# A recommender network's chunks: two turns and one copy placed elsewhere, and GpSimd's gathers told to wait on other semaphores

## The chip, the cores and the metric

One core of one Trainium2 chip runs the kernel. The metric is device time in microseconds (us) of one execution; where a kernel ran several times, the median is given. Each core has a matrix engine (TensorE, PE in the rows, its weight loads PEld), a vector engine (VectorE, DVE), an activation engine (ScalarE, ACT), GpSimd (POOL) and a queue engine (SyncE, SP).

## What is computed

A recommender model in float32 for 512 samples. A bottom network turns 13 dense numbers into a vector of 128. From 26 tables one row of 128 numbers each is fetched by the sample's indices. All 27 vectors are multiplied with each other in pairs, and a top network of five layers follows. Cut to what matters:

```python
bot_out = mlp(dense_x, [bw0, bw1, bw2])                       # 13 -> 512 -> 256 -> 128
gathered = stack([emb[t][sparse_x[:, t]] for t in range(26)]) # 26 rows of 128 a sample
features = concatenate([bot_out[:, None, :], gathered], 1)    # 27 x 128
Z = einsum('bnd,bmd->bnm', features, features)
x = concatenate([bot_out, Z[:, LI, LJ]], 1)                   # 128 + 351
return mlp(x, [tw0, tw1, tw2, tw3, tw4])                      # 479 -> 1024 -> 1024 -> 512 -> 256 -> 1
```

`mlp` multiplies, adds a bias and takes the larger of the result and zero in each layer.

## The kernel before

The 512 samples are four chunks of 128, and each chunk has two halves of 64. The kernel is written out engine by engine: each engine has its own list of instructions, which it runs in that order, and semaphores tie the lists together.

**GpSimd** issues 104 indirect gathers (L420), 26 for each chunk, 13 for each half. One gather fetches two tables' rows for 64 samples into `rows[:, i, :]`, of which there are 26, one set for all chunks. The 13 gathers of a half make four lots of 4, 4, 4 and 1, and each lot has its own semaphore. A gather for the next chunk may overwrite a lot when TensorE has turned it (`s_ft`, in `gather_lot`, L414). On top of this stands a second set of waits, `fill_pace` and `chunk_pace` (L352 to L405), which ties single gathers to the progress of the other engines. From the 37th gather on `chunk_pace(c, i)` counts i from 0 to 25 for each chunk c that TensorE works on: i = 0 to 15 fetch the last 16 gathers of chunk c + 1, i = 16 to 25 the first 10 of chunk c + 2. So i = 11 to 14 are the third lot of the second half of chunk c + 1, and i = 15 is its last lot. Chunk 2 has only i = 0 to 15, and chunk 3 has none.

**TensorE** works through `chunk(c)` (L980 to L1037). Layers 0, 1 and 2 of chunk c are cut into products of three matmuls (`product`, L797); between them stand the steps for the next chunk: `turn_lot(c + 1, h, j)` (L763) transposes a gathered lot into PSUM, and `dots_of(c + 1, h)` (L781) forms the pair products of a half. Before `dots_of`, the four lots of the half must be copied from PSUM to `featT`: lots 0 and 2 by ScalarE (L444, semaphore `s_fa`), lots 1 and 3 by VectorE (L607, `s_fd`). `dots_of` counts `s_z` up by one for each half. ScalarE and VectorE then copy the products out (L451, L452, L621, L622), SyncE writes them to a scratch area in device memory and reads them back as `pairs` in another layout (L293 to L313), and the next chunk's layer 0 starts from these.

After layer 0 and layer 1, TensorE turns each half of the result (`turn`, L875, `s_t`), ScalarE rounds it to its high half (`split_hi`, L457, `s_yh`), and VectorE computes the low half (`split_lo`, L651, `s_yl`). The counts `s_l[0]`, `s_l[1]` and so on say that a layer's half is summed up.

Of the kernel before, what the change touches and what calls it, by code (L numbers as in the profile page):

```python
# [29 lines left out]
HALVES = 2  # L30
# [70 lines left out]
def rec_kernel(nc, x_turned, sparse, emb, bw, small, w0_bot, w0_pairs, w1, w2, w3_in, top_rows, scratch, out):  # L101
    with ExitStack() as ctx:
# [234 lines left out]
        @block.gpsimd  # L337
        def _(pool):

            for t in range(PER_GATHER):  # L340
                pool.iota(index_base[t * HALF:(t + 1) * HALF], pattern=[[0, CHUNKS * HALVES], [PER_GATHER * VOCAB, GATHERS]],
                          base=t * VOCAB, channel_multiplier=0).then_inc(s_base, 1)
            pool.wait_ge(s_base, PER_GATHER)
            pool.memset(ident[:], 0.0).then_inc(s_ident0, 1)
            pool.wait_ge(s_ident0, 1)
            pool.affine_select(out=ident[:], in_=ident[:], compare_op=ALU.not_equal, fill=1.0, base=0,
                               pattern=[[-1, P]], channel_multiplier=1).then_inc(s_ident, 1)
            table = emb.rearrange("t v d -> (t v) d")

            def fill_pace(g):  # L352

                if g == 14:
                    pool.wait_ge(s_wb, 6)
                if g == 16:
                    pool.wait_ge(s_h1, B1 // P)
                if g == 18:
                    pool.wait_ge(s_ft, LOTS)
                if g == 20:  # L360
                    pool.wait_ge(s_z, 1)
                if g == 24:
                    pool.wait_ge(s_ft, LOTS + 1)
                if g == 26:
                    pool.wait_ge(s_ft, LOTS + 2)
                if g == 29:
                    pool.wait_ge(s_ft, 2 * LOTS)
                if g == 31:
                    pool.wait_ge(s_z, 2)

            def chunk_pace(c, i):

                lots = HALVES * LOTS * (c + 1)
                if c == 0 and i == 1:
                    pool.wait_ge(s_ft, lots + 1)
                if c > 0 and i == 0:
                    pool.wait_ge(s_l[2], 2 * c - 1)
                if c > 0 and i == 1:
                    pool.wait_ge(s_l[2], 2 * c)
                if i == 3:  # L380
                    pool.wait_ge(s_l[0], 2 * c + 1)
                if c > 0 and i == 5:
                    pool.wait_ge(s_l[3], c)
                if i == 6:
                    pool.wait_ge(s_t[0], 2 * c + 1)
                if i == 8:
                    pool.wait_ge(s_t[0], 2 * c + 2)
                if i == 10:
                    pool.wait_ge(s_ft, lots + 2)
                if i == 12:  # L390
                    pool.wait_ge(s_ft, lots + LOTS)
                if i == 15:
                    pool.wait_ge(s_z, 2 * c + 3)
                if i == 17:
                    pool.wait_ge(s_l[1], 2 * c + 1)
                if i == 18:
                    pool.wait_ge(s_ft, lots + LOTS + 2)
                if i == 19:
                    pool.wait_ge(s_ft, lots + 2 * LOTS)
                if i == 21:  # L400
                    pool.wait_ge(s_l[1], 2 * c + 2)
                if i == 22:
                    pool.wait_ge(s_z, 2 * c + 4)
                if i == 24:
                    pool.wait_ge(s_t[1], 2 * c + 2)  # L405

            def pace(g):

                if g < FIRST_PACED:
                    fill_pace(g)  # L410
                else:
                    chunk_pace((g - FIRST_PACED) // (HALVES * GATHERS), (g - FIRST_PACED) % (HALVES * GATHERS))

            def gather_lot(c, h, j):  # L414

                after(pool, s_ft, HALVES * LOTS * (c - 1) + LOTS * h + j + 1)
                for g in range(LOT * j, LOT * j + lot_size(j)):
                    i = h * GATHERS + g
                    pace(c * HALVES * GATHERS + i)
                    pool.indirect_dma_start(  # L420
                        rows[:, i, :], None, table,
                        bass.IndirectOffsetOnAxis(ap=index[:, c, i:i + 1], axis=0)).then_inc(s_gather[LOTS * h + j], 16)

            for c in range(CHUNKS):
                for h in range(HALVES):
                    pool.wait_ge(s_index, min(HALVES * c + h, 2) + 1)
                    for j in range(LOTS):
                        gather_lot(c, h, j)

        @block.scalar  # L430
        def _(act):
# [92 lines left out]
            def chunk(c):  # L524
                end = c == CHUNKS - 1
                pairs_hi(c, 0)
                pairs_hi(c, 1)
                if c > 0:
                    layer2_out(c - 1, 1)
                pairs_hi(c, 2)  # L530
                if c == 0:
                    feature_lot(1, 0, 0)
                split_hi(0, c, 0)
                if c > 0:
                    layer4_out(c - 1)
                    if not end:
                        feature_lot(c + 1, 0, 0)
                split_hi(0, c, 1)
                if c == 0:
                    weight_hi(UPPER)  # L540
                    act.wait_ge(s_w3, 16)
                    nc.scalar.copy(w3h[:], w3r[:]).then_inc(s_w3h, 1)
                if not end:
                    feature_lot(c + 1, 0, 2)
                    if c == 0:
                        weight_hi(UPPER + 1)
                    dots_out(c + 1, 0)
                    if c == 0:
                        weight_hi(UPPER + 2)
                    feature_lot(c + 1, 1, 0)  # L550
                    if c == 0:
                        weight_hi(UPPER + 3)
                    feature_lot(c + 1, 1, 2)
                split_hi(1, c, 0)
                if not end:
                    dots_out(c + 1, 1)
                split_hi(1, c, 1)
                layer2_out(c, 0)
# [195 lines left out]
        def _(pe):  # L754
# [225 lines left out]
            def chunk(c):  # L980
                end = c == CHUNKS - 1
                layer0(c, 0, 0)
                if c > 0:
                    turn2(c - 1, 1)
                layer0(c, 0, 1)
                layer0(c, 0, 2, end=True)
                if c > 0:
                    layer3(c - 1)
                layer0(c, 1, 0)
                layer0(c, 1, 1)  # L990
                turn(0, c, 0)
                if c > 0:
                    layer4(c - 1)
                layer0(c, 1, 2, end=True)
                layer1(c, 0, 0, hi_ready(0, c, 0))
                layer1(c, 0, 1)
                turn(0, c, 1)
                layer1(c, 0, 2)
                if not end:
                    if c > 0:  # L1000
                        turn_lot(c + 1, 0, 0)
                    turn_lot(c + 1, 0, 1)
                layer1(c, 0, 3)
                layer1(c, 1, 0)
                layer1(c, 1, 1)
                layer1(c, 1, 2)
                if not end:
                    turn_lot(c + 1, 0, 2)
                    turn_lot(c + 1, 0, 3)
                layer1(c, 1, 3)  # L1010
                layer1(c, 0, 4, hi_ready(0, c, 1))
                layer1(c, 0, 5)
                if not end:
                    dots_of(c + 1, 0)
                layer1(c, 0, 6)
                layer1(c, 0, 7)
                layer1(c, 1, 4)
                if not end:
                    turn_lot(c + 1, 1, 0)
                    turn_lot(c + 1, 1, 1)  # L1020
                layer1(c, 1, 5)
                turn(1, c, 0)
                if not end:
                    turn_lot(c + 1, 1, 2)
                    turn_lot(c + 1, 1, 3)
                layer1(c, 1, 6)
                layer1(c, 1, 7)
                if not end:
                    dots_of(c + 1, 1)
                layer2(c, 0, range(0, 2), hi_ready(1, c, 0))  # L1030
                turn(1, c, 1)
                layer2(c, 0, range(2, 4))
                layer2(c, 1, range(0, 4))
                layer2(c, 0, range(4, 8), hi_ready(1, c, 1))
                layer2(c, 1, range(4, 6))
                turn2(c, 0)
                layer2(c, 1, range(6, 8))  # L1037
# [43 lines left out]
```

## Time and profile before

| | |
|---|---|
| runs | 181.16, 181.80, 181.81 us, median 181.8 |
| the profiled execution | 183.31 us, its span 181.4 us |
| mean granted clock of TensorE | 0.972 of full speed |
| busy, of the span | TensorE 92%, its weight loads 71%, GpSimd 55%, VectorE 45%, ScalarE 37% |
| transfers | 19.91 MB, mean 110 GB/s |

The span is the part of the execution that the profile covers. A busy time alone doesn't say which engine is the bound. The chain that ended last is followed back from the last instruction, at each step to what released it; its shares say where the time of the end was spent. The waits say which engine stood still for whom, and the timelines show single instructions with their start, their duration and, in brackets, the idle time of their engine before them. The granted clock is 1.00 at 2.4 GHz and 0.50 at 1.2 GHz.

### The profile page before, as it was taken

Reading aid. Unit: us, or ns where it says so; the run is one execution under the profiler, and the core shown is the slowest. Engines: PE = TensorE matmul, PEld = TensorE weight load, DVE = VectorE, ACT = ScalarE, POOL = GpSimd, SP = SyncE. Lnnn points to the kernel's source line nnn. Section 1 sums busy time; section 2 is a strip of 40 time slices with the busy share of each in tenths; the row PEclk is TensorE's granted clock in tenths of the full one; section 3 lists DMA queues with packets and bytes.
Section 4 is the critical chain, followed back from the end, with each engine's and each line's share of the span. In section 5 each row is a group of like instructions: output and inputs, shape, how many; then the busy total and the mean of one; then the engine's idle time right before and its main releaser. Section 6 shows DMA issues by size and latency. Waiting matters only on the chain.

```text
span 181.4 us, 3287 instructions
## 1 busy us (share of the span) xinstructions
PE 166.1 (92%) x1340; PEld 128.2 (71%) x1340; DVE 82.1 (45%) x177; ACT 66.3 (37%) x103; POOL 100.2 (55%) x112
## 2 busy tenths in 40 slices
PE   2999999779099999899999999999998999999993
PEld 1435556448066888697878889977887897788892
DVE  3205498924117558773424346342424625411422
ACT  0576858535031547433024253111434412110201
POOL 4777777776766777777777777777771000000000
PEclk9999999978858999999999999999999999999999
DMA  3999973322498923343232254322213120000000
GB/s 91 372 311 387 388 260 94 77 50 50 104 263 304 378 65 92 69 102 72 50 61 52 51 109 83 89 47 59 56 46 72 23 49 10 0 4 0 0 0 0
DMA packets 10122, 19.91 MB, mean 110 GB/s; under 512 B 5638, under 2 KB 5770, under 8 KB 9980
## 3 DMA queue, kind: packets, MB, share of 16 engines
q1 hardware_dynamic: 6636, 12.89, 21.3%
q0 software_dynamic: 3328, 6.82, 16.9%
q8 instruction: 10, 0.16, 0.4%
q14 instruction: 4, 0.03, 0.1%
q10 hardware_dynamic: 144, 0.00, 0.0%
HBM read 18.26 MB, written 1.44 MB: 109 GB/s over the span
## 4 chain that ended last, share of the span: by engine, by line
PE 48%; POOL 26%; issue 11%; DMA 10%; DVE 2%; SPq 1%; ACT 1%; POOLq 0%; ACTq 0%; DVEq 0%
POOL rows L420 26%; PE acc L799 12%; PE acc L803 11%; PE acc L800 10%; DMA rows<-in_emb,index 6%; PE feat L781 4%; PE turned L875 3%; PE feat L763 2%; DMA pairs<-pair_scratch 2%; DMA pair_scratch<-dots 1%; DMA index_raw<-in_sparse 1%; PE turned L889 1%; PE feat L793 1%; PE turned L898 1%; PE turned L904 1%
## 5 line engine op out<-in xcount | busy, mean ns | idle before, releaser
L420 POOL DMA_INDIRECT rows<-in_emb,index x104 | 99.1, 953 | 35.7 <-issue 29.7
L799 PE MATMUL acc<-w1h,y_split 128*128 128x512 f32 x64 | 27.3, 427 | 0.0
L803 PE MATMUL acc<-w1h,y_split 128*128 128x512 f32 x64 | 25.6, 400 | 0.0
L444 ACT COPY featT<-feat 128x512 f32<-128x512 f32 x16 | 17.5, 1095 | 21.9 <-PE feat L763 21.8
L800 PE MATMUL acc<-w1l,y_split 128*128 128x512 f32 x64 | 25.1, 393 | 0.0
L457 ACT ACTIVATE y_split<-turned 128x512 fp32r<-128x512 f32 x16 | 9.8, 616 | 31.9 <-PE turned L875 31.9
L651 DVE SCALAR_TENSOR_TENSOR y_split<-turned,y_split 128x512 fp32r<-128x512 f32 x16 | 11.1, 692 | 22.9 <-ACT y_split L457 22.9
L799 PE MATMUL acc<-w2h,y_split 128*128 128x256 f32 x64 | 18.9, 295 | 0.0
L763 PE MATMUL feat<-ident,rows 128*128 128x128 f32 x104 | 15.2, 275 | 3.6 <-DMA rows<-in_emb,index 3.6
L803 PE MATMUL acc<-w2h,y_split 128*128 128x256 f32 x64 | 18.0, 282 | 0.0
L800 PE MATMUL acc<-w2l,y_split 128*128 128x256 f32 x64 | 17.9, 280 | 0.0
L763 PEld LDWEIGHTS feat<-ident,rows 128*128 128x128 f32 x104 | 12.2, 140 | 7.6 <-DMA rows<-in_emb,index 5.0
L799 PE MATMUL acc<-w0h,xh 117*128 117x512 f32 (+1 forms) x24 | 12.1, 505 | 5.0 <-ACT xh L464 4.8
L781 PEld LDWEIGHTS feat<-featT 128*59 128x59 f32 x448 | 13.3, 139 | 2.9 <-issue 2.1
L607 DVE COPY featT<-feat 128x512 f32<-128x512 f32 (+1 forms) x16 | 11.8, 736 | 7.5 <-PE feat L763 7.5
L803 PEld LDWEIGHTS acc<-w1h,y_split 128*128 128x128 f32 x64 | 12.0, 188 | 4.3 <-DVE y_split L651 1.7
L799 PEld LDWEIGHTS acc<-w1h,y_split 128*128 128x128 f32 x64 | 12.2, 190 | 3.1 <-ACT y_split L457 1.4
L781 PE MATMUL feat<-featT 128*59 128x54 f32 x448 | 14.2, 224 | 0.1
L800 PEld LDWEIGHTS acc<-w1l,y_split 128*128 128x128 f32 x64 | 12.1, 189 | 1.7
L621 DVE COPY dots<-feat 27x416 f32<-27x416 f32 x8 | 4.7, 587 | 17.1 <-PE feat L781 16.3
L799 PEld LDWEIGHTS acc<-w2h,y_split 128*128 128x128 f32 x64 | 12.0, 188 | 0.2
L800 PEld LDWEIGHTS acc<-w2l,y_split 128*128 128x128 f32 x64 | 12.0, 188 | 0.0
(103 smaller groups left out, 254.2 us busy)
## 6 DMA issues: line engine op xcount, KB each, us to landing
w1r<-in_w SPq DMA_DIRECT2D x8, 512.0 KB, 14.3
w2r<-in_w SPq DMA_DIRECT2D x4, 512.0 KB, 6.3
rows<-in_emb,index POOLq DMA_INDIRECT x104, 3.0
w0r<-in_w_pairs SPq DMA_DIRECT2D x3, 512.0 KB, 8.2
top<-in_top_rows SPq DMA_DIRECT2D x1, 1024.0 KB, 12.5
pair_scratch<-dots SPq DMA_DIRECT2D x8, 104.0 KB, 2.4
pair_scratch<-dots SPq DMA_DIRECT2D x8, 71.5 KB
v<-in_bw SPq DMA_DIRECT2D x1, 512.0 KB, 3.7
```

Of the source, the lines that this page charges most:

```text
L420: pool.indirect_dma_start(rows[:, i, :], None, table, bass.IndirectOffsetOnAxis(ap=index[:, c, i:i + 1], axis=0)).then_inc(s_gather[LOTS * ...
L444: nc.scalar.copy(*lot_out(h, j)).then_inc(s_fa, 1)
L457: nc.scalar.activation(yh[:, half, :], turned[half][:], ACT.Relu).then_inc(s_yh[layer], 1)
L607: nc.vector.tensor_copy(*lot_out(h, j)).then_inc(s_fd, 1)
L621: nc.vector.tensor_copy(*dot_quadrant(h, 2))
L651: nc.vector.scalar_tensor_tensor(out=yl[:, half, :], in0=turned[half][:], scalar=0.0, in1=yh[:, half, :].bitcast(F32), op0=ALU.max, op1=AL ...
L763: ins = nc.tensor.transpose(feat_bank(j)[:, i * P:(i + 1) * P], rows[:, h * GATHERS + LOT * j + i, :], ident[:])
L781: ins = nc.tensor.matmul(feat[QUAD * q:QUAD * q + PAIR_COLS, at:at + 2 * FEATS].rearrange("n (s m) -> n s m", s=2), samples.rearrange("d s ...
L799: nc.tensor.matmul(dst, ah, wh, start=first, stop=False)
L800: nc.tensor.matmul(dst, ah, wl, start=False, stop=False)
L803: return nc.tensor.matmul(dst, al, wh, start=False, stop=end)
L875: ins = nc.tensor.transpose(turned[half][:, i * P:(i + 1) * P], y_evac[:, half, i * P:(i + 1) * P], ident[:])
```

## The change

Three things are changed, for chunks 0 to 2 (the copy for 1 and 2 only).

In TensorE's list the turns of lots 2 and 3 of the next chunk's first half stand two products sooner.

In ScalarE's list the copy of lot 0 of the next chunk's first half stands behind the split of layer 0's second half instead of ahead of it.

In GpSimd's second set of waits, gather 6 waits for the low half of layer 0's first half (`s_yl`) instead of its turn (`s_t`). Gather 9 waits for the low half of the second half, where gather 8 waited for its turn. Gathers 12 and 19 wait for the copies of all four lots of a half (`s_fa` and `s_fd`) instead of the last lot's turn. The waits at gathers 10, 18 and 21 are taken out. The waits for the pair products (`s_z`) stand at gathers 13 and 20 instead of 15 and 22.

```diff
             def chunk_pace(c, i):
                 lots = HALVES * LOTS * (c + 1)
+                halves = 2 * HALVES * (c + 1)
...
                 if i == 6:
-                    pool.wait_ge(s_t[0], 2 * c + 1)
-                if i == 8:
-                    pool.wait_ge(s_t[0], 2 * c + 2)
-                if i == 10:
-                    pool.wait_ge(s_ft, lots + 2)
+                    pool.wait_ge(s_yl[0], 2 * c + 1)
+                if i == 9:
+                    pool.wait_ge(s_yl[0], 2 * c + 2)
                 if i == 12:
-                    pool.wait_ge(s_ft, lots + LOTS)
-                if i == 15:
+                    pool.wait_ge(s_fa, halves + 2)
+                    pool.wait_ge(s_fd, halves + 2)
+                if i == 13:
                     pool.wait_ge(s_z, 2 * c + 3)
                 if i == 17:
                     pool.wait_ge(s_l[1], 2 * c + 1)
-                if i == 18:
-                    pool.wait_ge(s_ft, lots + LOTS + 2)
                 if i == 19:
-                    pool.wait_ge(s_ft, lots + 2 * LOTS)
-                if i == 21:
-                    pool.wait_ge(s_l[1], 2 * c + 2)
-                if i == 22:
+                    pool.wait_ge(s_fa, halves + 4)
+                    pool.wait_ge(s_fd, halves + 4)
+                if i == 20:
                     pool.wait_ge(s_z, 2 * c + 4)
...
                 split_hi(0, c, 0)
                 if c > 0:
                     layer4_out(c - 1)
-                    if not end:
-                        feature_lot(c + 1, 0, 0)
                 split_hi(0, c, 1)
+                if c > 0 and not end:
+                    feature_lot(c + 1, 0, 0)
...
                 layer1(c, 0, 3)
                 layer1(c, 1, 0)
-                layer1(c, 1, 1)
-                layer1(c, 1, 2)
                 if not end:
                     turn_lot(c + 1, 0, 2)
                     turn_lot(c + 1, 0, 3)
+                layer1(c, 1, 1)
+                layer1(c, 1, 2)
                 layer1(c, 1, 3)
```

## Rows read from the trace of the kernel before

**Rows 1.** The page: busy time; granted clock in 40 slices; the chain by engine.

```profile
PE 166.1 (92%) x1340; PEld 128.2 (71%) x1340; DVE 82.1 (45%) x177; ACT 66.3 (37%) x103; POOL 100.2 (55%) x112
...
PEclk9999999978858999999999999999999999999999
...
PE 48%; POOL 26%; issue 11%; DMA 10%; DVE 2%; SPq 1%; ACT 1%; POOLq 0%; ACTq 0%; DVEq 0%
```

**Rows 2.** The waits of TensorE: for whom, us in total, times, longest.

```profile
PE acc L799 <- ACT xh L464: 4.8, 2, 4.4
PE feat L763 <- DMA rows<-in_emb,index: 3.6, 5, 1.5
...
```

**Rows 3.** Timeline of GpSimd: start, us, operation, idle time before and its releaser.

```profile
43.56 0.94 POOL L420 DMA_INDIRECT rows<-in_emb,index  x1 [1.05 <-PE feat L781]
...
55.18 1.08 POOL L420 DMA_INDIRECT rows<-in_emb,index  x1 [1.89 <-PE acc L803]
...
67.88 0.94 POOL L420 DMA_INDIRECT rows<-in_emb,index  x1 [0.30 <-issue]
...
70.38 0.94 POOL L420 DMA_INDIRECT rows<-in_emb,index  x1 [0.31 <-issue]
...
76.71 0.94 POOL L420 DMA_INDIRECT rows<-in_emb,index  x1 [0.30 <-issue]
...
100.53 0.94 POOL L420 DMA_INDIRECT rows<-in_emb,index  x1 [0.30 <-issue]
...
103.03 0.94 POOL L420 DMA_INDIRECT rows<-in_emb,index  x1 [0.30 <-issue]
...
133.39 0.94 POOL L420 DMA_INDIRECT rows<-in_emb,index  x1 [0.30 <-issue]
...
135.88 0.95 POOL L420 DMA_INDIRECT rows<-in_emb,index  x1 [0.30 <-issue]
```

**Rows 4.** Timeline of VectorE: first copies of pair products, and layer 0's first half.

```profile
43.33 0.59 DVE L621 COPY dots<-feat 27x416 f32<-27x416 f32 x1 [4.41 <-PE feat L781]
...
54.42 0.69 DVE L642 COPY y_evac<-acc 128x512 f32<-128x512 f32 x1 [1.41 <-PE acc L803]
...
68.48 0.58 DVE L621 COPY dots<-feat 27x416 f32<-27x416 f32 x1 [2.31 <-PE feat L781]
...
77.45 0.59 DVE L621 COPY dots<-feat 27x416 f32<-27x416 f32 x1 [1.29 <-PE feat L781]
...
102.25 0.58 DVE L621 COPY dots<-feat 27x416 f32<-27x416 f32 x1 [3.61 <-PE feat L781]
...
135.21 0.58 DVE L621 COPY dots<-feat 27x416 f32<-27x416 f32 x1 [3.61 <-PE feat L781]
```

**Rows 5.** Timeline of TensorE: the second half's lots 2 and 3.

```profile
72.45 0.60 PE L763 MATMUL feat<-ident,rows 128*128 128x128 f32 x4
73.71 0.33 PE L763 MATMUL feat<-ident,rows 128*128 128x128 f32 x1 [0.66 <-DMA rows<-in_emb,index]
...
106.23 0.71 PE L763 MATMUL feat<-ident,rows 128*128 128x128 f32 x5
...
140.30 0.33 PE L763 MATMUL feat<-ident,rows 128*128 128x128 f32 x1 [0.49 <-DMA rows<-in_emb,index]
```

**Rows 6.** Transfers: all gathers from start to landing, and the gather started at 114.26.

```profile
DMA to landing us min/median/max: 2.5/3.0/7.9
...
rows<-in_emb,index POOLq DMA_INDIRECT x1, 2.6
```

**Rows 7.** Timeline of SyncE's queue: the pairs of chunk 2's second half.

```profile
113.95 0.77 SPq L307 DMA_DIRECT2D pairs<-pair_scratch  x1
```

**Rows 8.** Timeline of ScalarE in chunk 1: the second split of layer 0.

```profile
95.34 0.65 ACT L457 ACTIVATE y_split<-turned 128x512 fp32r<-128x512 f32 x1
```

**Rows 9.** Stretches: us, busy time of PE, PEld, DVE, ACT, POOL, granted clock, DMA share, GB/s.

```profile
36.00:38.00 2.00, 0.66 (x4) 0.42 (x4) 0.91 (x2) 0.17 (x1) 1.39 (x3) 1.00 0.19 45
...
41.00:42.00 1.00, 1.00 (x26) 1.00 (x26) 0.00 (x0) 0.42 (x1) 0.69 (x2) 0.50 0.12 25
```

## The prediction

> **What bounds the kernel now.** I read the page first, for the shares of the engines and of the chain that ended last. TensorE is busy for 92% of the span; the chain runs on TensorE for 48%, on GpSimd for 26%, on transfers for 10% and through pauses marked issue for 11% [rows 1]. GpSimd holds more of that chain than any other engine beside TensorE, although it is busy for only 55% of the span: its gathers come one every 1.25 us without a break, as the two steps from gather 13 at 67.88 to gather 15 at 70.38 show (2.50 us) [rows 3], and most of the time between them is a fixed pause of 0.30.
>
> Next come the waits of TensorE [rows 2]. Two of its four lines touch this change. The longest, 4.8 us, is for the pairs' upper halves, almost all of it once, in the opening. The second, 3.6 us in five pieces, is for gathered rows. The other two lines are a weight load and the last layer's result. No line is a wait for a copied feature lot or for a split activation (y_split at L457 or L651): what ScalarE and VectorE do around the first half's turns is hidden as it stands.
>
> Last come the timelines, read side by side for one place that recurs in chunks 0, 1 and 2. I call T the moment at which VectorE begins to copy the first half's pair products (line 621), because that is the first row behind the end of `dots_of(c + 1, 0)`: 68.48, 102.25 and 135.21 [rows 4]. TensorE comes to the second half's third lot at 72.45 and 106.23 in the first two of them, 3.97 and 3.98 us after T (the third chunk repeats it), and without a wait would come to its last lot (a single gather, i = 15) 0.36 later [rows 5]. That gather starts at 70.38, 103.03 and 135.88 [rows 3]. In chunk 0 TensorE has to wait for it until 73.71, in chunk 2 until 140.30; in chunk 1 it is there just in time [rows 5]. So GpSimd has no slack at this place: a gather 15 that starts later moves TensorE and, as TensorE is full afterwards, the end.
>
> **The waits for pair products (the step that decides).** The wait on `s_z` is moved from gather 15 to gather 13, and from 22 to 20. At gather 15 it was free in chunks 0 and 1: T was 1.9 and 0.8 us before the gather, and in chunk 2 0.7 us before. Gather 13 starts at 67.88, 100.53 and 133.39 [rows 3], before T in all three. So GpSimd will now stand until T plus the time that a release takes. The nearest row is the same kind of wait in the opening: VectorE's copy begins at 43.33 and the gather held by the same count starts at 43.56, 0.23 later [rows 3, 4]. The other end is the wait for layer 0's first half: VectorE's copy at 54.42, the gather at 55.18, 0.76 later [rows 3, 4]. I take 0.23, since it is the same semaphore from the same instructions.
>
> Behind the waiting gather 13 stand gathers 14 and 15 in GpSimd's queue, with TensorE waiting for both. Gather 15 then starts at T + 0.23 + 2.50 = T + 2.73. From its start to TensorE's transpose it took 3.33 in chunk 0 (70.38 to 73.71) and 4.42 in chunk 2 [rows 3, 5]; the median of all gathers is 3.0 to landing, and one issued while a half's pairs were read back, at 114.26, landed in 2.6 [rows 6]. I keep chunk 0's own 3.33 there and take the median plus 0.05 for chunks 1 and 2; of the three gathers 15 only that one is far from the median, so I do not take its 4.42 over.
>
> Chunk 0: 68.48 + 0.23 + 2.50 + 3.33 = 74.54 instead of 73.71, **0.83 us**. Chunk 1: 102.25 + 0.23 + 2.50 + 3.05 = 108.03, where TensorE was ready at 106.59, **1.44 us**. Chunk 2: 135.21 + 0.23 + 2.50 + 3.05 = 140.99 instead of 140.30, **0.69 us**. The three add up, because each is counted from its own T, and T moves with TensorE: **2.96 us**. Part of each stall falls on the third lot, whose gather 14 lands near T + 4.5 while TensorE comes at T + 4.0. Chunk 3 has no gathers.
>
> Bounds: with a landing of 2.65 throughout the sum is 0.15 + 1.04 + 0.29 = 1.5 us; with 3.33 throughout and a release of 0.76 it is 1.36 + 2.25 + 1.50 = 5.1 us. Less than 1.5 would need landings nearer the shortest of all 104 gathers, 2.5 [rows 6].
>
> At this place the gathers newly overlap the first half's read-back of pairs. The row at hand is the gather at 114.26, issued 0.31 after the read-back began at 113.95, and it landed in 2.6 [rows 6, 7]. The Trainium skill (DMA: Bandwidth & Descriptors, section on queues, rings and completion order) says that a DMA engine takes turns between the queues that have work for it, packet by packet, which would stretch a gather beside a read-back. By that rule alone the 4.42 would be the better value for all three, and the sum 2.96 + 1.09 + 1.37 + 1.37 = 6.8 us; by the row it is the shorter one.
>
> **The second moved wait.** Gather 20 of chunk 0 starts at 76.71; the pair products of the second half are copied from 77.45 [rows 3, 4], so it is held to 77.68, some 1.0 us more. Gathers 20 to 25 and the next chunk's first ones run late by that. It costs nothing: they feed lots that TensorE turns more than 5 us after they land, and GpSimd comes to the next gather 13 before T + 0.23 again (100.53 + 0.83 + 0.97 = 102.33, against 102.25 + 0.83 + 0.23 = 103.31) and stands there anyway.
>
> **The waits for ScalarE's and VectorE's results.** Gathers 6 and 9 wait for the low halves of layer 0, gathers 12 and 19 for the copies of the four lots of a half; the waits at 10, 18 and 21 go. All of these results are there before the gather comes. In chunk 1 the latest one, the second split, ran at 95.34 on ScalarE [rows 8] and is pulled forward. Gathers 14 and 15 and all later ones lie behind these waits, so one that bound would cost its own length; by the rows none does. Cost nothing; the cover is GpSimd's own lateness.
>
> **The sooner turns and the moved copy.** The turns of the first half's lots 2 and 3 go two products forward. They are the same instructions, their gathers landed some 6 us before, and `dots_of` keeps its place, so T stays. ScalarE's copy of lot 0 now stands behind the second split, which had to wait for that copy's turn on TensorE and start at 95.34 [rows 8]. That frees the split and the low half behind it by about 2 us. TensorE waited for neither [rows 2]: no gain. What is queued behind the copy on ScalarE is the copy of lot 2, whose turn comes two products sooner, so `dots_of` gets it no later than before.
>
> **How this stands to the time.** The profiled execution took 183.31 us (span 181.4), 1.5 above the median of 181.8. As a difference the sum carries over: 183.31 + 2.96 = 186.3 for an execution of that kind, 181.8 + 2.96 = **184.8** for the median.
>
> **Rivals.**
>
> First, the clock falls. The stall becomes about 1.4 to 1.7 us in all three chunks, in two pieces. In the opening TensorE lost a similar amount: it was busy for 0.66 of the 2 us up to 38 and then ran at a granted clock of 0.50, which is 1.2 GHz, in the three windows of 1 us from 39 to 42, the last of which is shown [rows 9]. One such fall costs at least 3 x 0.5 = 1.5 us. Against it: chunk 0's present stall of 0.9 left the clock at full speed, as it is from the fourteenth slice on [rows 1], and the opening's idle time was larger, with the longest single wait for rows, 1.5, in it [rows 2]. One fall gives 186.3, two 187.8, three 189.3.
>
> Second, on the other side, the waits hold nothing. In an execution without the profiler TensorE may stand earlier against GpSimd than in this trace; the profiled one is 1.5 us longer than the median. It decides from the point where `dots_of(c + 1, 0)` ends 0.83 us earlier against gather 13 in chunk 0, 1.95 in chunk 1 and 2.05 in chunk 2 (T + 0.23 less the gather's start). Then every moved wait passes at once, GpSimd's pace sets both kernels, and the time stays at 181.8, at most 182.5. Against it: after the opening TensorE has few waits that could shrink [rows 2], and the points lie far off in two chunks of three.
>
> Third, a gain: gathers held back leave the transfers to the read-back, and TensorE's short waits for the pairs' upper halves after the opening, 0.4 us in all [rows 2], vanish. This gives 181.4 if the stalls do not come, and does not outweigh them if they do.
>
> **How the numbers follow.** Forecast 61% (183.3 to 186.9), clock 25% (186.3 to 189.3), nothing held 8%, gain and the rest 6%. The range 183.2 to 188.2 takes in the forecast's bounds and one fall, and leaves out the two small cases and most of the cases with two or three falls. About 0.5%, 0.9 us, is what a measurement of this kernel can tell from no change. The first two cases are slower by more than that, except for a small part: slower 0.88, same 0.08, faster 0.04.
>
> **What would show it.** Right: gather 13 of chunks 0, 1 and 2 with an idle time before it put down to the pair products of L781; gather 15 near T + 2.7; TensorE's wait for gathered rows up from 3.6 to some 6.5 us, at the last two lots of the second half; nothing changed at `dots_of`. Wrong: gather 13 running on at 1.25 us behind gather 12, or landings under 2.5 us, or a lower granted clock behind the stalls.

## The result, and the profile after

The changed kernel takes 183.96 us (median of its executions, 182.72 to 185.56); the kernel before, timed beside it, 182.13. The ratio is 1.0106 with an interval of 1.0076 to 1.0137, so it is slower by some 1.9 us. The profiled execution went from 183.31 to 184.79 us, its span from 181.4 to 182.9. The ratios here and below leave out every execution over 1.5% above the fastest of its kernel, which trims a kernel with more executions harder (of the 23 of the kernel before beside e9 to e12 it leaves out 11); for the experiments the median of all executions therefore stands beside them.

On the page, TensorE's and GpSimd's busy times are as before, the granted clock is low in the opening only, and GpSimd's share of the chain that ended last fell from 26% to 19% [rows 1]:

```profile
PE 166.5 (91%) x1340; PEld 128.2 (70%) x1340; DVE 82.2 (45%) x177; ACT 66.6 (36%) x103; POOL 100.2 (55%) x112
...
PEclk9999999978858999999999999999999999999999
...
PE 58%; POOL 19%; DMA 11%; issue 9%; DVE 2%; ACT 1%; POOLq 1%; DVEq 0%; ACTq 0%; SPq 0%
```

So GpSimd waits where it ran. TensorE's waits in the changed kernel (for whom, us in total, times, longest) show what that costs; the gathered rows cost 1.6 us more than before, and the 0.4 us for the pairs' upper halves outside the opening is gone [rows 2]:

```profile
PE feat L761 <- DMA rows<-in_emb,index: 5.2, 7, 1.5
PE acc L797 <- ACT xh L462: 4.4, 1, 4.4
```

The timelines tell it place by place. GpSimd in the changed kernel: gathers 13, 15 and 20 of chunk 0, 13 and 15 of chunk 1, 13 and 15 of chunk 2 (start, us, idle time before and its releaser):

```profile
68.60 0.94 POOL L418 DMA_INDIRECT rows<-in_emb,index  x1 [1.23 <-PE feat L779]
...
71.10 1.10 POOL L418 DMA_INDIRECT rows<-in_emb,index  x1 [0.30 <-PE feat L761]
...
78.55 0.94 POOL L418 DMA_INDIRECT rows<-in_emb,index  x1 [1.28 <-PE feat L779]
...
102.72 0.94 POOL L418 DMA_INDIRECT rows<-in_emb,index  x1 [0.76 <-PE feat L779]
...
105.21 0.94 POOL L418 DMA_INDIRECT rows<-in_emb,index  x1 [0.30 <-PE feat L761]
...
136.56 0.94 POOL L418 DMA_INDIRECT rows<-in_emb,index  x1 [0.69 <-PE feat L779]
...
139.05 0.95 POOL L418 DMA_INDIRECT rows<-in_emb,index  x1 [0.30 <-PE feat L761]
```

Every gather 13 has an idle time put down to the pair products, where before all three had the fixed pause alone [rows 3]. VectorE's first copies of the pair products, the two halves of each chunk in turn, are the T of the prediction and its counterpart for the second half:

```profile
68.46 0.58 DVE L619 COPY dots<-feat 27x416 f32<-27x416 f32 x1 [2.83 <-PE feat L779]
...
77.91 0.59 DVE L619 COPY dots<-feat 27x416 f32<-27x416 f32 x1 [1.07 <-PE feat L779]
...
102.58 0.58 DVE L619 COPY dots<-feat 27x416 f32<-27x416 f32 x1 [4.98 <-PE feat L779]
...
111.79 0.59 DVE L619 COPY dots<-feat 27x416 f32<-27x416 f32 x1 [0.86 <-PE feat L779]
...
136.42 0.58 DVE L619 COPY dots<-feat 27x416 f32<-27x416 f32 x1 [4.97 <-PE feat L779]
...
145.19 0.59 DVE L619 COPY dots<-feat 27x416 f32<-27x416 f32 x1
```

Gather 13 starts 0.14 behind T in each chunk and gather 15 2.63 or 2.64 behind it. TensorE at the last two lots of the second half, in the changed kernel:

```profile
73.31 0.66 PE L761 MATMUL feat<-ident,rows 128*128 128x128 f32 x4 [0.69 <-DMA rows<-in_emb,index]
74.17 0.33 PE L761 MATMUL feat<-ident,rows 128*128 128x128 f32 x1 [0.20 <-DMA rows<-in_emb,index]
...
107.39 0.99 PE L761 MATMUL feat<-ident,rows 128*128 128x128 f32 x5 [0.67 <-DMA rows<-in_emb,index]
...
141.60 0.77 PE L761 MATMUL feat<-ident,rows 128*128 128x128 f32 x5 [1.03 <-DMA rows<-in_emb,index]
```

TensorE now waits at the third lot in all three chunks, where before it waited for no third lot there [rows 5]. In chunk 2 of the kernel before it came to that lot without idle time:

```profile
139.20 0.60 PE L763 MATMUL feat<-ident,rows 128*128 128x128 f32 x4
```

These six copies cut the time into stretches, named by the chunk whose pair products are copied, which is one more than the chunk that TensorE works on. **A stretch of the first kind** runs from a chunk's first copy to its second and has gather 15 in it. **A stretch of the second kind** runs from a second copy to the next chunk's first and has the read-back of pairs and layers 2 and 0 in it. The stretches are worked out from the rows above and their like:

| us | first kind, chunks 1, 2, 3 | second kind, 1 to 2, 2 to 3 | first copy of chunk 1 to the end |
|---|---|---|---|
| before | 8.97, 8.08, 8.37 | 24.80, 24.88 | 112.92 |
| after | 9.45, 9.21, 8.77 | 24.67, 24.63 | 114.44 |

The loss is 0.48 + 1.13 + 0.40 = 2.01 us in the first kind; the second kind gives back 0.13 + 0.25, the tail 0.11. The sum is 1.52, the difference of the two profiled executions (1.48) and somewhat less than the 1.9 of the ratio.

### The profile page after: what moved, and what is told of

It reads as the page before. It is cut to its first block, busy times and chain, and to the rows that moved or that the text cites. A ratio compares the mean times of both kernels' runs of the same rounds, so it can differ in the third digit from the quotient of the medians.

```text
span 182.9 us, 3291 instructions
## 1 busy us (share of the span) xinstructions
PE 166.5 (91%) x1340; PEld 128.2 (70%) x1340; DVE 82.2 (45%) x177; ACT 66.6 (36%) x103; POOL 100.2 (55%) x112
## 3 DMA queue, kind: packets, MB, share of 16 engines
HBM read 18.26 MB, written 1.44 MB: 108 GB/s over the span
## 4 chain that ended last, share of the span: by engine, by line
PE 58%; POOL 19%; DMA 11%; issue 9%; DVE 2%; ACT 1%; POOLq 1%; DVEq 0%; ACTq 0%; SPq 0%
POOL rows L418 19%; PE acc L797 15%; PE acc L801 13%; PE acc L798 13%; DMA rows<-in_emb,index 7%; PE feat L779 4%; PE turned L873 3%; PE feat L761 3%; DMA pairs<-pair_scratch 1%; DMA pair_scratch<-dots 1%; PE turned L887 1%; DMA index_raw<-in_sparse 1%; PE turned L895 1%; PE turned L902 1%; PE turned L896 1%
```

## The experiments

All edits are to one of the two kernels. The summary first, then one by one; the last column is the trace's time from the first copy of chunk 1 to the end, which leaves out the opening.

| | ratio to before | interval | medians, this / before | to the end |
|---|---|---|---|---|
| e1: changed, pair waits at 15, 22 | 1.0012 | 0.996 to 1.0063 | 183.09 / 182.28 | 113.38 |
| e2: before, pair waits at 13, 20 | 1.0144 | 1.0082 to 1.0207 | 183.71 / 182.28 | 114.23 |
| e3: changed, pair waits at 13, 22 | 1.0172 | 1.0112 to 1.0231 | 184.27 / 182.28 | 114.42 |
| e4: changed, pair waits at 15, 20 | 1.0128 | 1.0077 to 1.0179 | 183.52 / 182.28 | 113.77 |
| e5: changed, pair waits at 11, 20 | 1.094 | 1.088 to 1.1001 | 199.09 / 182.8 | 129.14 |
| e6: before, gather 3 of chunk 0 free | 0.9994 | 0.9952 to 1.0037 | 181.76 / 182.8 | 112.37 |
| e7: before, no second set from 36 on | 0.9995 | 0.9954 to 1.0035 | 181.9 / 182.8 | 111.74 |
| e8: changed, pair waits at 14, 22 | 1.0133 | 1.0084 to 1.0181 | 183.94 / 182.8 | 113.27 |
| e9: the changed kernel again | 1.0101 | 1.0032 to 1.017 | 183.12 / 182.26 | 114.24 |
| e10: before, sooner turns and copy | 1.0141 | 1.0073 to 1.0209 | 183.5 / 182.26 | 113.99 |
| e11: e7, gather 20 of chunk 1 held | 1.0019 | 0.9972 to 1.0066 | 181.83 / 182.26 | 112.29 |
| e12: e7, gather 31 of the opening free | 0.9987 | 0.9944 to 1.0031 | 180.94 / 182.26 | 111.13 |

### The two waits for pair products, apart and together (e1 to e4)

e1 puts both back into their places in the changed kernel:

```diff
-                if i == 13:
+                if i == 15:
                     pool.wait_ge(s_z, 2 * c + 3)
...
-                if i == 20:
+                if i == 22:
                     pool.wait_ge(s_z, 2 * c + 4)
```

> The changed kernel with the waits for pair products put back to gathers 15 and 22. Theory A (these two waits are the whole loss): ratio to the kernel before 0.998 to 1.002, TensorE's wait for gathered rows back near 3.6 us, gather 13 of chunks 0 to 2 without idle time beyond the 0.30. Rival B (the waits for ScalarE's and VectorE's results or the sooner turns carry a part of the loss): 1.004 or more.

The ratio is 1.0012, TensorE's wait for gathered rows 3.9 us, and no gather 13 has more than its 0.30. The stretches of the first kind are 9.04, 8.29 and 8.64, together 0.55 us longer than before, where those of the changed kernel are 2.01 longer. So most of the loss goes with these waits. A rest of up to 0.6% can't be told from nothing by the interval; the trace keeps 0.46 us to the end and the median is 0.8 us above that of before, which is taken up at e10.

e2 moves only these two waits, in the kernel before:

```diff
-                if i == 15:
+                if i == 13:
                     pool.wait_ge(s_z, 2 * c + 3)
...
-                if i == 22:
+                if i == 20:
                     pool.wait_ge(s_z, 2 * c + 4)
```

> The kernel before with only the waits for pair products moved, to gathers 13 and 20. Theory A: the whole loss, 1.009 to 1.014, and the same idle times ahead of gathers 13 (about 1.2, 0.8 and 0.7 us) and 20. Rival B: 1.007 or less. Rival D (the sooner turns and the earlier split give something back that the changed kernel hides): above 1.014.

1.0144 lies just above theory A's range, on the side of rival D, and its interval takes in both. The stretches are 9.39, 9.22, 8.55 and 24.65, 24.64, within 0.3 us of those of the changed kernel. The two waits alone make the whole pattern.

e3 puts back only the second (20 to 22), e4 only the first (13 to 15), both in the changed kernel.

> The changed kernel with the second wait for pair products back at gather 22, the first one at 13. Theory A (the first wait alone decides, as GpSimd stands at the next gather 13 anyway): 1.009 to 1.014, no different from the changed kernel. Rival C (the wait at gather 20 carries part of the loss): 1.007 or less.

> The changed kernel with the first wait for pair products back at gather 15, the second one at 20. By theory A in its bare form the second wait costs nothing: 1.000. Worked out without the cover of the first: gather 20 is held 1 us, gather 15 of chunk 1 then starts near 104.0 and lands near 107.0 where TensorE is ready at 106.6, and chunk 2 loses a like amount: 1.002 to 1.006. Rival C: 1.006 or more.

With the first wait alone (e3) the time to the end is that of the changed kernel, 114.42 against 114.44: the second adds nothing to it. The ratio, 1.0172, is above theory A's range of 1.009 to 1.014, with an interval that reaches into it. Alone, the second wait does cost (e4). Gather 20 of chunk 0 stands for 1.22 us, the next gather 15 comes later, and the stretch of chunk 2 grows from 8.29 in e1 to 9.13. The like loss expected one chunk later did not come (8.56 against 8.64). GpSimd in e4, gather 20 of chunk 0 and gather 15 of chunk 1:

```profile
77.51 0.94 POOL L418 DMA_INDIRECT rows<-in_emb,index  x1 [1.22 <-PE feat L779]
...
103.72 0.94 POOL L418 DMA_INDIRECT rows<-in_emb,index  x1 [0.30 <-issue]
```

Gather 15 starts 2.18 behind its T (101.54) without any wait of its own, as GpSimd could not catch up in between. So the first wait covers the second, and the prediction's "costs nothing" held only under that cover. In time e4 came out at 1.0128, above the 1.002 to 1.006 expected and where rival C had it; its trace to the end is 0.39 above e1's, inside the range. Against rival C stands e3, where taking this wait away gives nothing back.

### How far the wait is moved (e5, e8)

e5 puts the first wait at gather 11, e8 at gather 14 (and the second back at 22).

```diff
-                if i == 13:
+                if i == 11:
                     pool.wait_ge(s_z, 2 * c + 3)
```

> The changed kernel with the first wait for pair products two gathers sooner still, at gather 11. Theory A (gather 15 lands a fixed time after the pair products and TensorE waits for it): two more gathers of 1.25 us behind the wait, so each stretch from the first half's pair products to the second half's grows from 9.45, 9.21 and 8.77 us to some 11.8, ratio to the kernel before 1.050 to 1.060. Rival E (the clock): stalls near 3.9 us bring the granted clock to 0.50 behind them, 1.5 us or more each, ratio 1.063 to 1.085. Rival F (the loss does not hang on this wait's place): 1.01.

1.094, above the ranges of theory A and of rival E, and more than two gathers explain. Waits of TensorE at the two lots in chunks 0 and 1 of e5:

```profile
76.09 0.66 PE L761 MATMUL feat<-ident,rows 128*128 128x128 f32 x4 [3.07 <-DMA rows<-in_emb,index]
77.45 0.47 PE L761 MATMUL feat<-ident,rows 128*128 128x128 f32 x1 [0.71 <-DMA rows<-in_emb,index]
...
116.15 0.66 PE L761 MATMUL feat<-ident,rows 128*128 128x128 f32 x4 [3.43 <-DMA rows<-in_emb,index]
117.08 0.33 PE L761 MATMUL feat<-ident,rows 128*128 128x128 f32 x1 [0.27 <-DMA rows<-in_emb,index]
```

And stretches of e5 behind the first of them (us; busy time of PE, PEld, DVE, ACT, POOL; granted clock; DMA share; GB/s):

```profile
74.00:76.00 2.00, 0.00 (x0) 0.00 (x0) 0.71 (x3) 0.00 (x0) 1.39 (x3) 1.00 0.36 70
76.00:78.00 2.00, 1.21 (x6) 0.97 (x7) 0.04 (x1) 1.22 (x2) 1.70 (x2) 0.68 0.39 78
...
82.00:83.00 1.00, 1.00 (x26) 1.00 (x24) 0.00 (x0) 0.00 (x0) 0.00 (x0) 0.50 0.00 0
83.00:84.00 1.00, 1.00 (x20) 0.94 (x17) 0.07 (x1) 0.09 (x1) 0.00 (x0) 0.72 0.00 0
84.00:86.00 2.00, 2.00 (x19) 2.00 (x19) 1.96 (x5) 1.49 (x3) 1.12 (x2) 1.00 0.07 16
```

TensorE stood for over 3 us and then ran at 0.50, which is 1.2 GHz, for five windows of 1 us (78 to 83, the last is shown). The pair products took 3.37 us there instead of 1.94. The stretches of the first kind are 15.07, 13.77 and 12.81, together 14.2 us longer than in the changed kernel. Gather 11 starts 0.64 behind T, where gather 13 started 0.14 behind, and with the two more gathers behind it gather 15 starts 5.62 to 5.64 behind T instead of 2.63 or 2.64. So both theory A and the rival of the clock have a part here: 9.0 us are the later start of gather 15, 3.0 in each chunk. The other 5.2 (2.6, 1.6 and 1.0) came behind that start, with the low clock. In the changed kernel TensorE's single waits at these lots are 0.2 to 1.0 us, and its granted clock stayed at full speed behind them.

> The changed kernel with the waits for pair products at gathers 14 and 22. Theory A: gather 15 starts 1.4 us after the pair products and lands 4.4 us after them, when TensorE is just ready (4.33): 0.998 to 1.003. A loss that goes with the place gather by gather without a threshold would give 1.005.

Here theory A's number missed: 1.0133, not 1.00, and medians 1.1 us apart. In e8 gather 15 of chunk 1 starts at 103.49, 1.38 behind T (102.11) as expected, but it lands 3.2 us later, in chunk 2 3.9, not the 3.0 expected. A gather in this place is thus a slow one, which the last section takes up. To the end the trace is 0.35 us longer than before: 0.26 and 0.27 are lost in the stretches of chunks 2 and 3 and 0.34 in those of the second kind, 0.49 is won in chunk 1. That is less than the time shows; the rest of e8's loss is not explained.

### GpSimd's slack (e6, e7, e12)

e6 frees gather 3 of chunk 0, e7 drops the second set of waits from gather 36 on, and e12 drops that of gather 31 in the opening as well:

```diff
-                if i == 3:
+                if c > 0 and i == 3:
                     pool.wait_ge(s_l[0], 2 * c + 1)
```

```diff
                 if g < FIRST_PACED:
                     fill_pace(g)
-                else:
-                    chunk_pace((g - FIRST_PACED) // (HALVES * GATHERS), (g - FIRST_PACED) % (HALVES * GATHERS))
```

```diff
-                if g == 31:
-                    pool.wait_ge(s_z, 2)
```

> The kernel before without the wait of gather 3 in chunk 0, on which GpSimd stood 1.6 us longer than its pause. Theory A (GpSimd has no slack at gather 15): the stalls of 0.9 us in chunk 0 and 0.75 in chunk 2 shrink to nearly nothing, ratio 0.991 to 0.996; the stretches from first to second pair products near 8.1 us in all three chunks. Rival G (the gather in its new place takes transfer time from the weights and the pairs of the opening): layer 0 of chunk 0 ends later and the ratio is 1.00 or more.

> The kernel before without any of the second set of waits from gather 36 on; the waits that keep a gather from overwriting rows stay. Theory A: as without the wait of gather 3, 0.991 to 0.996, since no other of these waits held GpSimd in the kernel before. Rival H (a pace holds transfers off the pairs' read-back): stretches from the second half's pair products to the next first half's grow, 0.998 or more.

> The kernel without the second set of waits from gather 36 on and without the wait of gather 31 in the opening, on which GpSimd stood 1.05 us. Theory A (TensorE no longer waits at gather 15 once that gather starts near the pair products): nothing more to gain there, 0.990 to 0.999 as without the waits from gather 36 on. Rival G (a gather in the opening's transfers delays the pairs of chunk 0): layer 0 of chunk 0 starts later than 49.8 us and the ratio is above 1.

The stretches of the first kind answer as theory A has it, but for one: 8.31, 8.08, 8.41 in e6, then 8.29, 8.11, 7.95 in e7 and 8.31, 8.11, 7.62 in e12, against 8.97, 8.08 and 8.37 before. The one is chunk 3 in e6, where gather 15 still starts 0.65 behind T. An earlier gather 15 removes TensorE's stall, and behind the opening e7 and e12 are 1.2 and 1.8 us shorter by the trace. TensorE's waits in e12:

```profile
PE acc L795 <- ACT xh L460: 4.7, 2, 4.6
...
PE feat L759 <- DMA rows<-in_emb,index: 2.5, 3, 1.5
```

In time theory A's 0.991 to 0.996 was missed in e6 and e7. In the ratio none of the three is clear of 1: the intervals of e6, e7 and e12 reach from 0.994 to 1.004. Rival H foresaw such a ratio for e7, but its longer stretches of the second kind are there by 0.10 us only (24.71 and 25.07). The medians are 1.0, 0.9 and 1.3 us lower. e12 is the fastest version found, with a median of 180.94 against 182.26, but by its interval it is not shown to beat the kernel before. e12's layer 0 of chunk 0 starts at 49.84, 0.14 later than before (49.70), and its ratio is not above 1, so the rival with the opening's transfers has little for it.

### The sooner turns alone, and the stretch that became shorter (e9 to e11)

> The changed kernel once more, beside the next three. Theory A: 1.007 to 1.014; the three stretches from first to second pair products together 2.0 us longer than before (25.4 us), the two stretches from second pair products to the next first ones together 0.4 us shorter than before (49.7 us). If the shortening was chance, these come out at 49.6 to 49.9.

1.0101. The stretches are 9.40, 9.24, 8.55 (together 1.8 longer than before) and 24.65, 24.65 (0.4 shorter): the pattern comes back.

e10 is the kernel before with the last two hunks of the change (the copy, the turns) and no change on GpSimd.

> The kernel before with only the sooner turns and the moved copy, every wait of GpSimd as before. Theory A (hidden before and after): 0.997 to 1.003, stretches from first to second pair products 8.1 to 9.1 us as before. Rival B (they cost or give something): a ratio off 1 by more than its interval.

Theory A's number missed again: 1.0141, with medians 1.2 us apart. Its trace shows no new wait at the turns. It has stretches of 9.06, 8.11 and 8.69, and of 25.34 and 25.00, and its 1.07 us over before lie mostly in two places that the turns do not touch: in the first of the second kind, where TensorE waits 0.71 us for the pairs' upper halves once, and in chunk 3, where it waits 0.81 us for gather 15 instead of 0.49. e1 and e8, the other kernels with the sooner turns and no pair wait at 13 or 20, have medians 0.8 and 1.1 above before as well, and 113.38 and 113.27 to the end. So the sooner turns may cost several tenths of a us by themselves; that it is they, and by which step, is not shown. With the waits at 13 in place nothing of it is left in the trace: e2 lacks the turns and e9 has them, and both take from the first copy of chunk 1 to the end 114.24 or 114.23 us.

e11 is e7 with one wait put back:

```diff
                 if g < FIRST_PACED:
                     fill_pace(g)
+                elif g == FIRST_PACED + HALVES * GATHERS + 20:
+                    pool.wait_ge(s_z, 6)
```

> The kernel without the second set of waits from gather 36 on, and with one wait put back: gather 20 of chunk 1 waits for the second half's pair products. Theory I (gathers held at that place leave the transfers to the scratch write and the read-back): the stretch from the second pair products of chunk 2 to the first ones of chunk 3 falls from 25.07 us, without that wait, to 24.65; the one from chunk 1 to chunk 2, which has no such wait, stays where it was. If the shortening came from elsewhere: 24.9 or more.

The stretch from chunk 2 to chunk 3 is 24.65, the one without the wait 24.95, as theory I has it. But the latter should have stayed at the 24.71 of e7, so an unheld stretch moves by 0.24 for other reasons. Over all the traces, the first stretch of the second kind is 24.64 to 24.67 in the five kernels that hold gather 20 of chunk 0 (after, e2, e4, e5, e9) and 24.61 to 25.34 in the nine that don't; for the second stretch, five of six that hold are at 24.63 to 24.65 (e5, at 25.04, is the sixth), and seven of eight that don't are at 24.80 to 25.12 (e12, at 24.56, is the eighth). Three of the seventeen unheld stretches (e1, e3 and e12) are thus as short as the held ones, and e3, which holds neither, has 0.27 of the 0.38. The scratch write behind these copies is no shorter in the changed kernel (2.38 us from its issue to the first read-back, 2.35 before), but the read-back's last part is: from its issue to ScalarE's rounding of it 2.31 us before (116.30 to 118.61) and at most 2.04 after (117.79 to 119.83). Holding gather 20 leaves out about one gather ahead of this, and TensorE's wait for the read-back mostly goes. That the held gather is the cause is likely by the counts, but not shown, and neither is how one gather would act on the read-back. The held gather costs as much on the other side: in e11 the held GpSimd brings gather 15 to 2.25 behind T, and the stretch of chunk 3 grows from 7.95 to 8.47.

## Why the prediction was right

The forecast was 184.8 for the median of 181.8 shown then, a difference of 2.96 us. Measured are 1.9 us by the ratio and 1.5 in the trace: slower, inside the range (181.8 x 1.0106 = 183.7), with a sum that was half as large again as it should have been. The 1.5 of the trace lies at the lower bound of the prediction's 1.5 to 5.1, and it got there by smaller stalls and by a gain that the sum did not have.

**The bound.** That GpSimd had no slack at gather 15 is shown by the traces from both sides: later gathers lengthen the stretch (e2, e3, e5), earlier ones shorten it (chunk 1 in e6, chunks 1 and 3 in e7 and e12). In time only the first side is clear of the scatter.

**The deciding step** is the first wait for pair products, as forecast (e3). Its terms were mis-sized. 0.83, 1.44 and 0.69 were predicted; the stretches grew by 0.48, 1.13 and 0.40. Each is some 0.3 too large for two reasons. The release took 0.14 us instead of the 0.23 of the opening. And gather 15 reached TensorE's transpose 3.07 after its start in chunk 0 (71.10 to 74.17) instead of 3.33, and landed after 2.8 us in chunks 1 and 2, where 3.0 was taken.

**The read-back** was left at nothing in the sum. The third rival had a gain of 0.4 us there as a case by itself; 0.38 came, beside the stalls and not in place of them. Held gathers go with it in e11 and in most other traces; that they are its cause is not shown, as e3 has most of it without them.

**The second wait** costs nothing, by the reason given, GpSimd's later stand at gather 13. Its hold was mis-sized: gather 20 starts 0.64 behind the copy, not 0.23. e4 shows the price without that cover.

**The waits for ScalarE's and VectorE's results.** Gathers 6, 9 and 12 wait for none of them in the trace after; gather 19 has the fixed 0.30 before it. Nothing, as forecast, within what e1 can tell.

**The sooner turns and the copy.** The mechanism forecast is in the trace: the split of chunk 1 starts at 93.64 instead of 95.34 [rows 8], with nobody waiting for it. ScalarE in chunk 1 of the changed kernel:

```profile
93.64 0.60 ACT L455 ACTIVATE y_split<-turned 128x512 fp32r<-128x512 f32 x1 [2.22 <-PE turned L873]
94.78 1.10 ACT L442 COPY featT<-feat 128x512 f32<-128x512 f32 x1 [0.55 <-PE feat L761]
```

But "no gain, no loss" is not what e10 measured. In the changed kernel nothing of this is seen; by itself the step may have missed by several tenths of a us, and the cause is open.

**The clock.** The rival needed one fall for 1.5 us. Single waits of 1.03 us at most brought none, those of 3.1 to 3.4 in e5 brought three. What e5 lost there beside the gathers is 2.6, 1.6 and 1.0 us, so the prediction's least price of 1.5 for one fall did not hold for the third. **GpSimd's pace as the bound of both kernels**, with waits that hold nothing, is refuted by the idle time before every gather 13.

## What to carry to other kernels

Where two engines run in step without slack, a wait that "only paces" one of them is priced from the event it waits for: event, plus release, plus everything queued behind it up to what the other engine needs. A second wait in the same queue can look free because the first one covers it, so each is to be tried alone. And here the stalls of about one us cost their own length, while those of three us cost TensorE's clock as well.

## What the runs showed that was not expected

**A gather's landing depends on where it starts against the pair products.** Gathers 14 and 15 that start no later than 0.2 us behind T land in 2.8 to 3.1 us (e7, e12). From 0.7 to 1.9 behind T they take 3.2 to 4.4, with one exception at 3.0; in the changed kernel gather 14, at 1.39, took 3.4, 3.4 and 3.8. From 2.1 to 2.3 it is 2.9 to 3.2, and from 2.6 on 2.8 to 3.0 again. The scratch write is issued about 1.3 us behind T (111.60 against 110.33 before). So the gathers that start shortly ahead of the write or with it are the slow ones, and those beside the read-back are not. This bears on the rule of the Trainium skill weighed ahead of the result (DMA: Bandwidth & Descriptors, queues, rings and completion order): the rows agree with it beside the scratch write and show no such stretch beside the read-back. That the write is the cause was not tried by taking it away.

**A release costs more ahead of a lot's first gather.** Gather 13, in the middle of a lot, starts 0.14 behind VectorE's copy by the same event. Gather 20, the first of its lot, with that lot's own wait ahead of it, starts 0.64 behind (77.91 to 78.55, 111.79 to 112.43). In e5 gather 11, also the first of its lot, starts 0.64 behind the very copy that gather 13 follows by 0.14. Gather 3, the other end of the prediction's bounds at 0.76, is such a first one as well; gather 31, at 0.23, is not. So the prediction's two ends belong to two kinds of places, and it took the right one, with some luck: its reason was the same semaphore, and gather 20 shows that this alone doesn't give the short one. That the lot's wait makes the difference was not tried by itself.

**The opening sets much of the scatter.** Executions of the kernel before differ by 4 to 6 us (180.2 to 183.9, 179.6 to 185.2). Those with a mean granted clock of 0.981 have spans of 178.5 to 180.6, most of those at 0.972 spans of 180.8 to 182.0. In the profiled executions of before and after the low clock lies only in the opening. The changed kernel's two traces, after and e9, differ by 1.7 us in their span, and 1.5 of it lie ahead of chunk 1's first copy (68.46 and 66.96). A change of one us in the later chunks is therefore read more safely from stretches of the trace than from a few executions' times.
